# VectorE copies the last 256 of a head's 1280 turned probability columns, ScalarE the first 1024

## Chip, cores and metric

One Trainium2 chip, one core. The metric is the device time of one launch in microseconds, the median of the runs. The kernel computes one layer of a small language model in fp32.

## What is computed

The reference, cut to what matters here (8 sequences of 512 tokens, width 256, 16 heads of 64 with 4 key and value heads, one layer):

```python
h = gelu(codebook[x] @ W1 + b1) @ W2 + b2
y = layernorm(h)
q = rotate(y[..., 128:] @ Wq); k = y[..., 128:] @ Wk; v = y[..., :128] @ Wv
att = q @ k.T / 8 + exp(alibi_log_slopes)[head] * (pos_q - pos_k), masked to pos_q >= pos_k
e = exp(att - max(att)); att = e / (1 + sum(e))
h = h + (att @ v) @ Wo
y = layernorm(h)
h = h + (gelu((y @ U1) @ V1 + c1) @ U2) @ V2 + c2
```

## The kernel before, in words

The first part (`token_table`) computes the token layers for all 2048 codebook rows once and stores them as a table. The second part (`layer`) gathers the rows of each batch and does attention and the feed-forward layers. It is written out by hand for each engine: five instruction streams that meet at semaphores, each in the order of its code.

The attention runs in slots, one head per slot, `s` from 0 to 127 and then some slots to drain; a batch has 16 slots. In slot `s`, head `s` is scored on TensorE in three pieces (`scores`, L940: 512 columns, 384 and 128, then 256), because causal masking leaves a triangle of 512 + 384 + 256 + 128 = 1280 columns. VectorE adds the mask, scales, and takes the least value of a row, one instruction for each of the four query blocks (`least_of`, L727 to L737, the tile `least`; the text calls them the minima). ScalarE applies the exponential with the sums of rows (`exps`, L603). In the next slot VectorE inverts the sums (`invert`, L739) and GpSimd scales the probabilities (`normalize`, L573). With a lag of two slots, TensorE turns the head's probabilities with ten 128x128 transposes into three banks of PSUM (`turn`, L954, into `turn_ps`), ScalarE copies them to SBUF in one instruction (`move`, L610 to L614, into `turned_sb`, two buffers), and every second slot TensorE multiplies two heads' turned probabilities with the values (`values`, L964). There is one `turn_ps`, so the next head's transposes wait until the copy is done.

The order in `turn_ps` is that of `K_AT`: key block 0 at columns 0 to 511, block 1 at 512 to 895, block 3 at 896 to 1023, block 2 at 1024 to 1279. The last 256 columns fill half of the third bank.

Other work is placed in the slots by `first(s)` and `second(s)`, L406 and L419: q in every even slot, k in every fourth; in slots 3 to 6 of a batch the output projection of the batch before (`w`, 24 products each); in slot 7 the turning of the next batch's normalized rows (`x`), in slots 10 and 11 its values (`v`); in slots 10 and 12 the normalized rows of the batch before (`y`) and its feed-forward layers in a burst (`f`, `g`), in slot 15 their last product (`d`). The operands of most products are split into a high and a low half: ScalarE copies the high half out of PSUM (`high`), VectorE subtracts it for the low one (`low`). The norms of rows lie on VectorE (`norm_front`, `norm_back`), in slots 3, 5, 7 and 9. VectorE's order in a slot is: inversion, first three minima, low halves of q or k, fourth minimum, low half of the output of two heads every second slot, then the rest. TensorE's scores use two banks in turn, so that the third piece waits for the first minimum, and the next slot's second piece for the fourth (`ring_opened`, L833).

Of the kernel before, what the change touches and what calls it, by code (L numbers as in the profile page):

```python
# [9 lines left out]
ACT = mybir.ActivationFunctionType  # L10
# [13 lines left out]
TRI = T * (NT + 1) // 2  # L24
# [4 lines left out]

Q_AT = {3: 0, 0: 512, 2: 640, 1: 1024}  # L30
K_AT = {0: 0, 1: 512, 3: 896, 2: 1024}

Q_ORDER = (3, 2, 0, 1)
UNITS = ((3,), (2, 0), (1,))
# [363 lines left out]
ALL = B * HEADS  # L398
# [63 lines left out]
def layer(nc, part, env):  # L462
# [4 lines left out]
    def sem(name):  # L467
        return part.enter_context(nc.semaphore(name))

    def sb(name, shape, dt=F32):  # L470
# [32 lines left out]
    k_full, k_high, k_low = sem("k_full"), sem("k_high"), sem("k_low")  # L503
    scored, biased, exped, recip_done, normed = (sem("scored"), sem("biased"), sem("exped"), sem("recip_done"),
                                                 sem("normed"))
    turned, moved, valued = sem("turned"), sem("moved"), sem("valued")
    o_high, o_low = sem("o_high"), sem("o_low")
    w_full, h_added = sem("w_full"), sem("h_added")
    u_full, u_high, u_low = sem("u_full"), sem("u_high"), sem("u_low")
# [36 lines left out]
    with nc.Block() as block:  # L546
# [54 lines left out]
        @block.scalar  # L601
        def _(act):
            def exps(s, m):  # L603
                q = Q_ORDER[m]
                act.wait_ge(biased, NT * s + m + 1)
                at = probs[:, s % P_RING, Q_AT[q]:Q_AT[q] + P * (q + 1)]
                act.activation(at, at, ACT.Exp, bias=least[:, s % P_RING, q:q + 1], scale=-1.0,  # L607
                               accum_out=sums[:, s % P_RING, q:q + 1]).then_inc(exped, 1)

            def move(s):  # L610
                act.wait_ge(turned, s + 1)
                if s >= 2:
                    act.wait_ge(valued, s - 1)
                act.activation(turned_sb[:, s % 2, :], turn_ps, ACT.Copy).then_inc(moved, 1)  # L614

            def high(kind, n, m):
                if kind == "q":
                    act.wait_ge(q_full, n + 1)
                    for e in range(2):
                        s = 2 * n + e  # L620
                        if s >= 4:
                            act.wait_ge(scored, len(UNITS) * (s - 3))
                        at = slice(e * D, (e + 1) * D)
                        act.activation(q_both[at, s % 4, :], a_of("q", n, 0)[at, :], ACT.Copy).then_inc(q_high, 1)  # L624
                if kind == "k":
                    act.wait_ge(k_full, n + 1)
                    if n >= 2:
                        act.wait_ge(scored, len(UNITS) * REP * (n - 1))
                    act.activation(k_hi[:, n % 2, :], a_bank, ACT.Copy).then_inc(k_high, 1)
                if kind == "x":  # L630
                    act.wait_ge(x_full, KD * n + m + 1)
                    if m == 1 and n >= 1:
                        act.wait_ge(v_full, 2 * n)
                    act.activation(pos_hi[:, n % 2, :] if m == 0 else tok_hi[:, :], a_of("x", n, m), ACT.Copy)\
                        .then_inc(x_high, 1)
                if kind == "y":
                    act.wait_ge(y_full, KD * n + m + 1)
                    if m == 0 and n >= 1:
                        act.wait_ge(d_full, 2 * n)
                    act.activation(y_hi[:, m, :], y_bank[m], ACT.Copy).then_inc(y_high, 1)  # L640
                if kind == "u":
                    act.wait_ge(u_full, n + 1)
                    act.activation(rank_both[:, :], c_bank, ACT.Copy).then_inc(u_high, 1)
                if kind == "f":
                    e = KF * n + m
                    act.wait_ge(ff_full, e + 1)
                    if e >= FF_RING:
                        act.wait_ge(ff_used, e - FF_RING + 1)
                    act.activation(ff[:, e % FF_RING, :], bank(RING_NO[kind, n, m] % 2), ACT.Gelu_apprx_tanh, bias=g["c1_col"][:, m:m + 1])\
                        .then_inc(ff_made, 1)  # L650
                if kind == "g" and m == KF - 1:
                    act.wait_ge(ff_used, KF * (n + 1))
                    act.activation(z_hi, c_bank, ACT.Copy).then_inc(z_high, 1)  # L653

            def o_part(p):
                act.wait_ge(valued, 2 * p + 2)
                if p >= O_RING:
                    act.wait_ge(w_full, NT * ((p - O_RING) // PAIRS + 1))
                act.activation(o_hi[:, p % O_RING, :], o_bank, ACT.Copy).then_inc(o_high, 1)  # L659

            for use in opening:
                high(*use)
            for s in range(SLOTS):
                if 1 + LAG <= s < ALL + 1 + LAG:
                    move(s - 1 - LAG)
                for use in first(s):
                    high(*use)
                for m in range(NT - 1):
                    if s < ALL:
                        exps(s, m)  # L670
                if (s - LAG) % 2 == 0 and 2 + LAG <= s <= ALL + LAG:
                    o_part((s - 2 - LAG) // 2)
                if s < ALL:
                    exps(s, NT - 1)
                for use in second(s):
                    high(*use)

        @block.vector
        def _(dve):
# [25 lines left out]
            def norm_back(name):  # L705
# [18 lines left out]
                                            ALU.subtract, ALU.mult)  # L724
                ins.then_inc(xn_done, 1)

            def least_of(s, m):  # L727
                q = Q_ORDER[m]
                at = slice(Q_AT[q], Q_AT[q] + P * (q + 1))
                unit = RING_NO["s", s, UNIT_OF[q]]  # L730
                if s >= P_RING:
                    dve.wait_ge(turned, s - P_RING + 1)
                dve.wait_ge(scored, len(UNITS) * s + UNIT_OF[q] + 1)
                dve.tensor_tensor_reduce(out=probs[:, s % P_RING, at],  # L734
                                         in0=bank(unit % 2)[:, UNIT_AT[q]:UNIT_AT[q] + P * (q + 1)],
                                         in1=causal[:, at], scale=slope[:, s % HEADS:s % HEADS + 1], scalar=3e38,
                                         op0=ALU.add, op1=ALU.min, accum_out=least[:, s % P_RING, q:q + 1]).then_inc(biased, 1)  # L737
# [62 lines left out]
            for s in range(SLOTS):  # L800
                i, j = divmod(s, HEADS)
                if 1 <= s <= ALL:
                    invert(s - 1)
                if s < ALL:
                    least_of(s, 0)
                    least_of(s, 1)
                    least_of(s, 2)
                for use in first(s):
                    low(*use)
                if s < ALL:  # L810
                    least_of(s, 3)
                if (s - LAG) % 2 == 0 and 2 + LAG <= s <= ALL + LAG:
                    o_rest((s - 2 - LAG) // 2)
                for use in second(s):
                    low(*use)
                if i + 1 < B and j == 3:
                    norm_front(("x", i + 1))
                if i + 1 < B and j == 5:
                    norm_back(("x", i + 1))
                if i >= 1 and j == 5 + LAG:  # L820
                    norm_front(("y", i - 1))
                if i >= 1 and j == 7 + LAG:
                    norm_back(("y", i - 1))

        @block.tensor
        def _(pe):
# [127 lines left out]
            def turn(s):  # L954
                pe.wait_ge(normed, s + 1)
                if s >= 1:
                    pe.wait_ge(moved, s)
                for k in range(NT):
                    for q in range(k, NT):
                        mm = pe.transpose(turn_ps[:, K_AT[k] + P * (q - k):K_AT[k] + P * (q - k + 1)],  # L960
                                          probs[:, s % P_RING, Q_AT[q] + P * k:Q_AT[q] + P * (k + 1)], ident[:, :])
                mm.then_inc(turned, 1)

            def values(s):  # L964
                b, n = divmod(s, HEADS)
                if n == 0:
                    pe.wait_ge(v_kept, 2 * b + 2)
                if s >= 2:
                    pe.wait_ge(o_low, s // 2)
                pe.wait_ge(moved, s + 2)  # L970
                for k in range(NT):
                    for e in range(2):
                        rows = slice(e * D, (e + 1) * D)
                        mm = pe.matmul(o_bank[rows, P * k:T], v_sb[:, b % 2, k, n // REP, :],  # L974
                                       turned_sb[:, (s + e) % 2, K_AT[k]:K_AT[k] + T - P * k],
                                       start=k == 0, stop=k == NT - 1, skip_group_check=True, tile_position=(0, e * D))
                mm.then_inc(valued, 2)
# [50 lines left out]
```

## Time and profile before

| | |
|---|---|
| median of 3 runs | 1024.96 us (1024.83 to 1025.38) |
| profiled execution | 1025.75 us, span 1023.9 us |
| mean granted TensorE clock | 0.963 |
| busy: TensorE products, weight loads | 883.8 us, 681.8 us |
| busy: VectorE, ScalarE, GpSimd | 648.4 us, 700.5 us, 630.8 us |
| ScalarE's copies of turned probabilities | 128, 157.7 us |

The span reaches from the first to the last instruction; the profiled execution's own time has another 1.85 us around it. Durations of instructions are taken from that one execution, so a sum of them is set against its own time. An instruction's row can give the idle time of its engine ahead of it and what ended it, in brackets. Of two instructions on one engine the second can start before the first is over, so durations and distances between starts differ.

### The profile page before, as it was taken

What the parts mean: (1) busy time and instruction counts of PE and PEld (TensorE: products, weight loads), DVE (VectorE), ACT (ScalarE), POOL (GpSimd) and SP (SyncE); (2) the same over time, 40 slices, a digit from 0 to 9 for tenths busy, and PEclk for the clock granted to TensorE, in tenths of its full rate; (3) what the DMA queues carried; (4) which work ended last, traced back from release to release, by engine and by line L of the source; (5) the groups of instructions that cost most, each with busy time, mean ns of one, the idle gap of its engine ahead of it and who ended that gap; (6) DMA issues with size and microseconds to landing.
All of it is one profiled execution on the core that took longest, in us unless ns stands there. A gap on an engine that the chain in (4) does not pass through costs nothing.

```text
span 1023.9 us, 17066 instructions
## 1 busy us (share of the span) xinstructions
PE 883.8 (86%) x5616; PEld 681.8 (67%) x5616; DVE 648.4 (63%) x2000; ACT 700.5 (68%) x1564; POOL 630.8 (62%) x599
## 2 busy tenths in 40 slices
PE   6999369999888997899888979899889988998776
PEld 5898246768656775578657855686567765786563
DVE  4566377777837776476747784778457774667321
ACT  5332067996768777786788677867687777878713
POOL 6000249898747966586748774787569674868420
PEclk9999679999999999999999999999899999999997
DMA  9200100000000000000001000000000000000000
GB/s 259 49 21 21 42 21 1 2 12 12 1 1 21 22 1 1 12 30 1 1 1 43 1 1 1 27 16 1 1 21 22 1 1 1 22 1 1 1 21 21
DMA packets 13782, 18.89 MB, mean 18 GB/s; under 512 B 2320, under 2 KB 11696, under 8 KB 13696
## 3 DMA queue, kind: packets, MB, share of 16 engines
q1 hardware_dynamic: 11088, 10.62, 3.3%
q0 software_dynamic: 2608, 7.18, 2.7%
q8 instruction: 46, 0.75, 0.3%
q14 instruction: 40, 0.33, 0.1%
HBM read 11.51 MB, written 6.29 MB: 17 GB/s over the span
## 4 chain that ended last, share of the span: by engine, by line
PE 47%; DVE 15%; ACT 11%; issue 10%; POOL 5%; DMA 0%; DVEq 0%; POOLq 0%; ACTq 0%
PE ps L846 14%; PE ps L974 8%; PE ps L960 8%; ACT probs L607 6%; PE ps L950 5%; DVE probs L734 4%; PE ps L951 4%; PE ps L930 3%; POOL probs L577 3%; PE ps L924 2%; DVE q_both L751 2%; ACT turned_sb L614 2%; POOL h L565 1%; DVE xn L723 1%; PE ps L925 1%
## 5 line engine op out<-in xcount | busy, mean ns | idle before, releaser
L577 POOL TENSOR_SCALAR probs<-probs,recip 128x512 f32<-128x512 f32 (+3 forms) x512 | 546.2, 1084 | 220.7 <-DVE recip L743 220.3
L734 DVE CUSTOM_DVE_ANT_0 probs<-ps,causal,slope 128x512 f32<-128x512 f32 (+3 forms) x512 | 259.5, 547 | 62.4 <-PE ps L951 56.9
L607 ACT ACTIVATE probs<-probs,least 128x512 f32<-128x512 f32 (+3 forms) x512 | 282.0, 553 | 24.6 <-DVE least L734 20.1
L614 ACT ACTIVATE turned_sb<-ps 128x1280 f32<-128x1280 f32 x128 | 157.7, 1232 | 115.1 <-PE ps L960 114.9
L950 PE MATMUL ps<-k_hi,q_both 128*128 128x512 f32 (+3 forms) x512 | 185.5, 362 | 25.8 <-DVE least L734 23.0
L974 PE MATMUL ps<-turned_sb,v_sb 128*64 128x512 f32 (+3 forms) x1024 | 152.0, 438 | 23.1 <-ACT turned_sb L614 23.1
L960 PE MATMUL ps<-ident,probs 128*128 128x128 f32 x1280 | 167.1, 279 | 3.9 <-POOL probs L577 3.7
L951 PE MATMUL ps<-k_lo,q_both 128*128 128x512 f32 (+3 forms) x512 | 153.9, 326 | 0.0
L960 PEld LDWEIGHTS ps<-ident,probs 128*128 128x128 f32 x1280 | 148.8, 145 | 5.7 <-POOL probs L577 5.2
L974 PEld LDWEIGHTS ps<-turned_sb,v_sb 128*64 128x64 f32 x1024 | 73.1, 136 | 111.1 <-issue 96.5
L950 PEld LDWEIGHTS ps<-k_hi,q_both 128*128 128x128 f32 x512 | 98.0, 191 | 71.5 <-DVE least L734 47.7
L951 PEld LDWEIGHTS ps<-k_lo,q_both 128*128 128x128 f32 x512 | 98.6, 192 | 4.5
L607 ACT ACTIVATION_READ_ACCUMULATOR probs<-probs,least 128x1 f32 x512 | 96.2, 188 | 0.0
L624 ACT ACTIVATE q_both<-ps 64x512 fp32r<-64x512 f32 x128 | 75.4, 589 | 26.2 <-PE ps L846 24.7
L751 DVE TENSOR_TENSOR q_both<-ps,q_both 64x512 fp32r<-64x512 f32 x128 | 88.1, 689 | 7.8 <-ACT q_both L624 4.1
L846 PE MATMUL ps<-wo_hi,o_hi 128*128 128x256 f32 x224 | 62.6, 280 | 0.0
L846 PE MATMUL ps<-wo_lo,o_hi 128*128 128x256 f32 x224 | 62.6, 279 | 0.0
L846 PE MATMUL ps<-wo_hi,o_lo 128*128 128x256 f32 x224 | 62.5, 279 | 0.0
L243 ACT ACTIVATE hid<-ps,b_col 128x512 f32<-128x512 f32 x32 | 22.0, 688 | 57.0 <-PE ps L367 56.8
L792 DVE TENSOR_TENSOR o_lo<-ps,o_hi 128x512 fp32r<-128x512 f32 x64 | 44.2, 690 | 22.7 <-ACT o_hi L659 22.6
L783 DVE TENSOR_TENSOR y_lo<-ps,y_hi 128x512 fp32r<-128x512 f32 x8 | 5.5, 691 | 81.4 <-ACT y_hi L653 81.4
L580 POOL MEMSET minus_half<- 128x4 f32 x1 | 0.1, 101 | 90.5 <-POOLq L147 90.5
(163 smaller groups left out, 1515.1 us busy)
## 6 DMA issues: line engine op xcount, KB each, us to landing
out_dram<-h SPq DMA_DIRECT2D x7, 512.0 KB, 2.9
rows<-in_L_tok_codebook_dram SPq DMA_DIRECT2D x4, 512.0 KB, 8.5
token_table<-made SPq DMA_DIRECT2D x8, 256.0 KB, 2.3
w_f<-in_L_tok_W_dram SPq DMA_DIRECT2D x2, 512.0 KB, 6.4
w_f<-in_L_tok_W_dram SPq DMA_DIRECT2D x4, 256.0 KB, 8.4
wo_f<-in_L_attn_Wo_dram POOLq DMA_DIRECT2D x1, 1024.0 KB, 10.4
wq_f<-in_L_attn_Wq_dram POOLq DMA_DIRECT2D x1, 512.0 KB, 7.2
v_f<-in_L_ffn_V_dram POOLq DMA_DIRECT2D x2, 256.0 KB, 7.5
```

Of the source, the lines that this page charges most:

```text
L577: ins = pool.tensor_scalar(at, at, recip[:, s % P_RING, q:q + 1], None, ALU.mult)
L607: act.activation(at, at, ACT.Exp, bias=least[:, s % P_RING, q:q + 1], scale=-1.0, accum_out=sums[:, s % P_RING, q:q + 1]).then_inc(exped, 1)
L614: act.activation(turned_sb[:, s % 2, :], turn_ps, ACT.Copy).then_inc(moved, 1)
L624: act.activation(q_both[at, s % 4, :], a_of("q", n, 0)[at, :], ACT.Copy).then_inc(q_high, 1)
L734: dve.tensor_tensor_reduce(out=probs[:, s % P_RING, at], in0=bank(unit % 2)[:, UNIT_AT[q]:UNIT_AT[q] + P * (q + 1)], in1=causal[:, at], sc ...
L751: dve.tensor_tensor(q_both[to, s % 4, :], a_of("q", n, 0)[at, :], q_both[at, s % 4, :].bitcast(F32), ALU.subtract).then_inc(q_low, 1)
L792: dve.tensor_tensor(o_lo[:, p % O_RING, :], o_bank, o_hi[:, p % O_RING, :].bitcast(F32), ALU.subtract)\
L846: mm = pe.matmul(dst, w, x, start=n == 0, stop=n == len(parts) - 1)
L950: pe.matmul(dst, w, k_hi[:, slot, 0:P * (q + 1)], start=True, stop=False)
L951: mm = pe.matmul(dst, w, k_lo[:, slot, 0:P * (q + 1)], start=False, stop=True)
L960: mm = pe.transpose(turn_ps[:, K_AT[k] + P * (q - k):K_AT[k] + P * (q - k + 1)], probs[:, s % P_RING, Q_AT[q] + P * k:Q_AT[q] + P * (k + 1 ...
L974: mm = pe.matmul(o_bank[rows, P * k:T], v_sb[:, b % 2, k, n // REP, :], turned_sb[:, (s + e) % 2, K_AT[k]:K_AT[k] + T - P * k], start=k == ...
```

## The change

ScalarE's copy ends at column 1024. VectorE gets a copy of the other 256 columns, with a semaphore of its own, `moved_rest`. It stands in VectorE's stream between the inversion and the first minimum of slot `s`, for head `s - 3`, and waits, as ScalarE's copy does, for that head's transposes and for the buffer. TensorE's transposes wait for both copies; the value products wait for the second one ahead of their third block (key block 2).

```diff
+REST_AT = 1024
...
-                act.activation(turned_sb[:, s % 2, :], turn_ps, ACT.Copy).then_inc(moved, 1)
+                act.activation(turned_sb[:, s % 2, 0:REST_AT], turn_ps[:, 0:REST_AT], ACT.Copy).then_inc(moved, 1)
...
+            def move_rest(s):
+                dve.wait_ge(turned, s + 1)
+                if s >= 2:
+                    dve.wait_ge(valued, s - 1)
+                dve.tensor_copy(turned_sb[:, s % 2, REST_AT:TRI], turn_ps[:, REST_AT:TRI]).then_inc(moved_rest, 1)
...
                 if 1 <= s <= ALL:
                     invert(s - 1)
+                if 1 + LAG <= s < ALL + 1 + LAG:
+                    move_rest(s - 1 - LAG)
                 if s < ALL:
                     least_of(s, 0)
...
                     pe.wait_ge(moved, s)
+                    pe.wait_ge(moved_rest, s)
...
                 pe.wait_ge(moved, s + 2)
                 for k in range(NT):
+                    if k == 2:
+                        pe.wait_ge(moved_rest, s + 2)
```

VectorE's stream at the start of a slot (L741 and L743 are the inversion, L734 the minima), before:

```order
L741 TENSOR_SCALAR recip<-sums 128x4 [waits exped]
L743 RECIPROCAL recip<-recip 128x4 [waits v_step]
L734 ISA probs,least<-ps,causal,slope 128x512 [waits scored,turned]
L734 ISA least 128x1
L734 ISA probs,least<-ps,causal,slope 128x384 [waits scored,turned]
```

and with the change, where these lines are L748, L750 and L741:

```order
L748 TENSOR_SCALAR recip<-sums 128x4 [waits exped]
L750 RECIPROCAL recip<-recip 128x4 [waits v_step]
L732 COPY turned_sb<-ps 128x256 [waits valued,turned]
L741 ISA probs,least<-ps,causal,slope 128x512 [waits scored,turned]
L741 ISA least 128x1
L741 ISA probs,least<-ps,causal,slope 128x384 [waits scored,turned]
```

The copy is one more instruction between the reciprocal and the first minimum; everything else on VectorE keeps its order.

TensorE's stream at the value products of an even slot, the third scores and the transposes behind them, with the change:

```order
L986 MATMUL ps<-turned_sb,v_sb 64x512 [waits moved,o_low]
L986 MATMUL ps<-turned_sb,v_sb 64x512
L986 MATMUL ps<-turned_sb,v_sb 64x384 x2
L986 MATMUL ps<-turned_sb,v_sb 64x256 [waits moved_rest]
L986 MATMUL ps<-turned_sb,v_sb 64x256
L986 MATMUL ps<-turned_sb,v_sb 64x128 x2
L959 MATMUL ps<-k_hi,q_both 128x256 [waits biased]
L960 MATMUL ps<-k_lo,q_both 128x256
L970 MATMUL ps<-ident,probs 128x128 [waits moved_rest,moved,normed]
```

Nothing moved on TensorE; two of its instructions have one wait more, and the third pair of value products has one at all.

## Rows read from the trace of the kernel before

**Rows 1.** The page: busy time, share of the span and instructions of each engine.

```profile
PE 883.8 (86%) x5616; PEld 681.8 (67%) x5616; DVE 648.4 (63%) x2000; ACT 700.5 (68%) x1564; POOL 630.8 (62%) x599
```

**Rows 2.** Busy time by stretch: us, each engine, granted clock, DMA.

```profile
core 0: us, PE busy (x) PEld busy (x) DVE busy (x) ACT busy (x) POOL busy (x), PEclk, DMA share, GB/s
226.00:335.00 109.00, 96.65 (x626) 73.37 (x626) 73.21 (x238) 82.62 (x189) 76.65 (x71) 0.98 0.03 11
444.00:554.00 110.00, 97.40 (x628) 73.50 (x626) 73.97 (x239) 83.19 (x189) 77.50 (x73) 0.98 0.03 11
482.00:502.00 20.00, 15.72 (x100) 10.82 (x98) 17.93 (x57) 16.04 (x39) 15.71 (x15) 0.98 0.00 1
```

**Rows 3.** Timeline of slots 5 and 7: start, duration, instruction, idle before and releaser.

```profile
463.81 1.24 ACT L614 ACTIVATE turned_sb<-ps 128x1280 f32<-128x1280 f32 x1 [2.49 <-PE ps L960]
464.37 0.75 DVE L734 CUSTOM_DVE_ANT_0 probs<-ps,causal,slope 128x512 f32<-128x512 f32 x1 [0.57 <-PE ps L951]
...
478.65 0.75 DVE L734 CUSTOM_DVE_ANT_0 probs<-ps,causal,slope 128x512 f32<-128x512 f32 x1 [0.94 <-PE ps L951]
```

**Rows 4.** The chain of waits, slots 7 to 10: start, time on it, what.

```profile
482.80 0.69 DVE tok_lo L760
...
493.98 1.66 DVE xn L723 x4
...
500.04 0.49 ACT y_hi L640
...
501.16 0.69 DVE y_lo L776
```

**Rows 5.** Timeline: who waits for the first minimum in slots 3, 8, 10, 15.

```profile
450.74 0.39 PE L950 MATMUL ps<-k_hi,q_both 128*128 128x256 f32 x1 [0.81 <-DVE least L734]
...
486.44 0.72 ACT L607 ACTIVATE probs<-probs,least 128x512 f32<-128x512 f32 x1 [0.69 <-DVE least L734]
...
496.67 0.72 ACT L607 ACTIVATE probs<-probs,least 128x512 f32<-128x512 f32 x1 [0.85 <-DVE least L734]
...
538.74 0.38 PE L950 MATMUL ps<-k_hi,q_both 128*128 128x256 f32 x1 [0.43 <-DVE least L734]
```

**Rows 6.** Timeline: who waits for ScalarE in slots 2 and 14.

```profile
443.79 0.22 DVE L741 TENSOR_SCALAR recip<-sums 128x4 f32<-128x4 f32 x1 [1.08 <-ACT probs L607]
...
445.02 0.65 PE L974 MATMUL ps<-turned_sb,v_sb 128*64 128x512 f32 x2 [0.72 <-ACT turned_sb L614]
...
532.18 0.17 DVE L741 TENSOR_SCALAR recip<-sums 128x4 f32<-128x4 f32 x1 [2.05 <-ACT probs L607]
```

**Rows 7.** Groups by line and shape: busy us, mean ns of one, idle before.

```profile
L614 ACT ACTIVATE turned_sb<-ps 128x1280 f32<-128x1280 f32 x128 | 157.7, 1232 | 115.1 <-PE ps L960 114.9
...
L659 ACT ACTIVATE o_hi<-ps 128x512 fp32r<-128x512 f32 x64 | 38.2, 598 | 8.6 <-PE ps L974 7.1
...
L303 DVE CAST hid_hi<-hid 128x512 fp32r<-128x512 f32 x32 | 13.7, 427 | 32.0 <-ACT hid L243 24.1 <-issue 7.7
...
L773 DVE TENSOR_TENSOR h<-ps,h 128x256 f32<-128x256 f32 x28 | 11.9, 424 | 40.8 <-PE ps L846 40.8
...
L765 DVE COPY v_sb<-ps 128x512 f32<-128x512 f32 x16 | 11.1, 691 | 11.9 <-PE ps L846 11.7
...
L339 DVE CAST wq_hi<-rot 128x1024 fp32r<-128x1024 f32 x1 | 0.7, 685 | 0.0
```

**Rows 8.** Timeline at the end of slot 3.

```profile
454.08 0.64 PEld L960 LDWEIGHTS ps<-ident,probs 128*128 128x128 f32 x6 [0.24 <-POOL probs L577]
454.08 0.42 DVE L773 TENSOR_TENSOR h<-ps,h 128x256 f32<-128x256 f32 x1 [2.19 <-PE ps L846]
...
454.42 0.42 DVE L696 BATCH_NORM_STATS2 stats<-h 128x6 f32<-128x256 f32 x1
```

**Rows 9.** Busy time by stretch, behind the wait for `y_lo`, batches 3 and 6.

```profile
500.00:506.00 6.00, 4.10 (x21) 4.02 (x22) 2.32 (x7) 1.65 (x4) 3.94 (x3) 0.72 0.00 0
829.00:834.00 5.00, 3.05 (x22) 2.82 (x22) 2.80 (x6) 2.01 (x3) 3.62 (x3) 1.00 0.00 0
```

More of the change, by code:

```diff
@@ L505, in layer @@
                                                  sem("normed"))
-    turned, moved, valued = sem("turned"), sem("moved"), sem("valued")
+    turned, moved, moved_rest, valued = sem("turned"), sem("moved"), sem("moved_rest"), sem("valued")
     o_high, o_low = sem("o_high"), sem("o_low")
```

## The prediction

> **What bounds the kernel now.** First I read the share of busy time: TensorE is busy for 86% of the span and no other engine for 70% [rows 1], so each stage has to be asked which wait ends last. Next come the stretches by batch: a batch of 16 slots takes 109 us, and the stretch from 226 holds the same 626 matrix products and 0.98 of the clock as the one from 444 [rows 2]. I number slots as the code does, `s % 16`, and look at one such period, 444 to 554 us. Third, the chain of waits and the timeline of that period. Three kinds of slots come out.
>
> Kind A, slots 4 to 7, 11, 12 and 0: TensorE is the bound. ScalarE waits for the transposes (2.49 us before its copy) and VectorE for the next scores (0.57 and 0.94 us) [rows 3]. The scores come out of TensorE 0.56 us behind the end of the transposes, since 464.37 follows 463.81.
>
> Kind B, slots 8, 9, 10, 3 and 15: VectorE is late. In slots 8 and 10 ScalarE waits 0.69 and 0.85 us for the first minimum, and the chain runs over VectorE from `tok_lo` at 482.80 to `y_lo` at 501.16, with ScalarE on it only for short ends such as the 0.49 us of `y_hi`, never with its copy [rows 4, 5]. VectorE is busy for 17.9 of the 20 us from 482 to 502 [rows 2]. In slots 3 and 15 TensorE waits for the first minimum as well, 0.81 and 0.43 us [rows 5].
>
> Kind C, slots 2 and 14: ScalarE is late. VectorE waits 1.08 us for the last exponential of slot 1 and 2.05 for that of slot 13, and TensorE 0.72 us for ScalarE's copy before the value products of slot 2 [rows 6].
>
> **The change, part by part.** There are 128 heads, so 128 copies change and 128 are added.
>
> *ScalarE's copy shrinks from 1280 to 1024 columns.* It takes 1232 ns now; a copy of 512 columns from PSUM by the same engine takes 598 ns [rows 7]. The slope is (1232 - 598) / 768 = 0.826 ns a column, so 256 columns are worth 0.21 us, 27 us of busy time in all. Only the slots of kind C can use it.
>
> *VectorE gets a copy of 256 columns.* The nearest row is the addition of 256 columns from PSUM, 424 ns; what follows it starts 0.34 us behind its start (454.08 to 454.42) [rows 7, 8]. I take 0.34 us as what one copy puts into VectorE's queue, and some 0.42 us as its own duration, 54 us of busy time. Upper end: no overlap with the next instruction, 0.42. Lower end: the rate of VectorE's copies between SBUF tiles, 427 ns for 512 columns and 685 for 1024 [rows 7], which is 0.50 ns a column, thus 298 ns for 256 and 0.22 less the same overlap of 0.08. I don't take the lower end, since VectorE's copy out of PSUM, `v_sb`, takes 691 ns for 512 columns [rows 7].
>
> The Trainium skill (VectorE: DVE Perf Modes, "Why PSUM operands drop a tier") says that an fp32 operand in PSUM keeps VectorE at one element a cycle; the rows of 691 and 427 ns agree, and without that rule the sum below would be +4.6 us. The same page ("The DRAIN you can't avoid") has the next operation start only when the pipe is empty, a few cases aside, which would charge 0.42 us and give +10.3; the start 0.34 us behind a 424 ns instruction [rows 8] speaks for the smaller price.
>
> *The copy stands between the inversion and the first minimum of each slot.* GpSimd's scaling starts from the reciprocal, which stays ahead of the copy. Behind the copy on VectorE are four minima, for which ScalarE's exponentials wait, and the first of which also frees the bank of TensorE's third scores; then the low halves of q, k and o. It waits for the transposes of three slots back. TensorE issues them before the scores that the first minimum needs, so the wait by itself holds nothing up. In kind A the copy starts with ScalarE's, at 463.81, and is over at 464.23, before the minimum could start at 464.37: cost nothing. The margin is 0.14 us, and that is the cover to watch.
>
> *TensorE's two new waits.* The transposes need the copy of the head before, which VectorE ends early in the same slot; the value products need it before their third block, when it ended earlier than ScalarE's larger part. Both cost nothing.
>
> *Kind B, slots 8 to 10.* Three copies lie on the chain from `tok_lo` to `y_lo` [rows 4]: 3 x 0.34 = 1.02 us a batch. ScalarE's 0.21 us don't come off, because it waits there anyway.
>
> *Kinds C and B, slots 14 to 3.* Slot 14 gains 0.21 us. In slot 15 the minimum moves by 0.34, net +0.13, and TensorE carries that through slot 0. In slot 1 k's copy on ScalarE waits for TensorE, so the new 0.34 is mostly hidden; slot 2 gives back some 0.1, as its minima now release TensorE later. In slot 3 another 0.34 delays the third scores and the 24 products behind them, but the transposes behind those waited 0.24 us for GpSimd [rows 8], which takes up some 0.2. What reaches slot 4 is about +0.17.
>
> A full batch thus loses 1.02 + 0.17 = 1.2 us. Six batches (1 to 6) have both stretches: +7.2. Batch 0 has no feed-forward work behind it; there two or three copies around slots 6 and 7 count and the slots of kind C give a little back, +0.5. Batch 7 has no next batch to normalize; I give it two copies less one 0.21, +0.6 with its slot 15. The last three heads' copies on ScalarE, with nothing else beside them, give back 0.2. The sum is 7.2 + 0.5 + 0.6 - 0.2 = **+8.1 us**, on the profiled 1025.75 us: 1033.9. The median of the runs is 0.8 lower, so I forecast **1033.1 us**.
>
> **TensorE's clock.** After its wait for `y_lo` TensorE lost half its clock in batch 3 (granted clock 0.72 over 500 to 506 us, which is 1.2 instead of 2.4 GHz for 3.4 of the 6 us), but none of it at the same place in batch 6 (1.00 over 829 to 834) [rows 9]. In 3.4 us at half clock up to 1.7 us are lost. TensorE now idles longer ahead of that point, so batch 6 may fall too, while others may escape as everything moves by some microseconds. I add nothing and put 1.7 us for each such stretch into the range.
>
> **The rivals.** *Faster:* VectorE is idle for 375 us (1023.9 - 648.4) [rows 1], and its copies fall into it; what stays is ScalarE's 0.21 us in slots 2 and 14 of 8 batches, -3.4 us, 1021.6. For it: VectorE's waits for scores in kind A [rows 3]. It decides if VectorE stands idle for 0.34 us or more before the first minimum in slots 3, 8 to 10 and 15; there others wait for it instead [rows 4, 5]. 7%. *No change:* the copies are late in slots 8 to 10, but TensorE makes it up in slots 11 to 13. Against: its work there starts only with `y_lo` [rows 4]. About +1 us, 1026. 5%. *Much slower:* in kind A the copy isn't over when the scores are, for instance because it starts later than ScalarE's or the two reads of PSUM slow each other. From 0.14 us more it decides; 0.2 us in six slots of eight batches are +10 on top, 1043. Against: VectorE's 256 columns from PSUM take 424 ns on the mean of 28 [rows 7] and 0.42 us where a matrix product and a weight load start with them [rows 8]. 8%. On that case the Trainium skill (PSUM — Partial Sum Buffer, "Specifications (TRN2)") says that the two engines read PSUM at full rate as long as they don't meet in one bank, and here VectorE's columns lie in a bank of their own; no run yet shows it for this copy. *It doesn't do what it says:* the order of instructions shows the copy and its waits in place, so this has no chance.
>
> **How the numbers follow.** Main case 80%, rivals 7, 5 and 8. Its own bounds: 0.22 us a copy gives 3 x 0.22 + 0.04 = 0.7 a batch and +4.6 in all, 1029.6 (1025.75 + 4.6 - 0.8); 0.42 gives 1.26 + 0.25 = 1.5 and +10.3, 1035.3. A stretch of clock less at the low end and two more at the high end make 1027.9 to 1038.7. I give 1028.0 to 1038.5; the faster and the much slower rival and half of the one without change lie outside. A measurement here can tell about 0.2%, 2 us. Faster 7%, same 6%, slower 87%.
>
> **What would show it.** VectorE's copy near 420 ns x128, ScalarE's near 1020; ScalarE's waits for the first minimum up by 0.3 us in slots 8 and 10; the stretch from `tok_lo` to `y_lo` longer by about 1.0 us in each full batch; each full batch 1.2 us longer than the 109 now; in kind A VectorE still waiting for scores, 0.1 us or more. Wrong would be a batch less than 0.4 us longer, or a copy that the scores wait behind in kind A.

## The result and the profile after

The changed kernel takes 1037.13 us (median of 4 runs, 1035.27 to 1038.3) against 1025.17 for the kernel before beside it: a ratio of 1.011, 95% interval 1.0088 to 1.0133. It is slower, by 12 us where 8.1 were forecast; the time lies inside the range. The profiled execution took 1038.3 us, its span 1036.5, 12.6 more than before, at a mean granted clock of 0.954 (0.963 before).

The page's busy times and the groups by line and shape of the changed kernel (busy us, mean ns of one, idle before it and releaser) answer to [rows 1, 7]:

```profile
PE 895.0 (86%) x5616; PEld 690.0 (67%) x5616; DVE 684.6 (66%) x2128; ACT 677.5 (65%) x1564; POOL 630.5 (61%) x599
...
L615 ACT ACTIVATE turned_sb<-ps 128x1024 f32<-128x1024 f32 x128 | 130.3, 1018 | 120.1 <-PE ps L970 120.1
...
L741 DVE CUSTOM_DVE_ANT_0 probs<-ps,causal,slope 128x512 f32<-128x512 f32 x128 | 95.2, 744 | 7.1 <-PE ps L960 4.6
...
L732 DVE COPY turned_sb<-ps 128x256 f32<-128x256 f32 x128 | 52.7, 412 | 18.5 <-PE ps L970 18.3
```

The two copies cost what was forecast, 1018 and 412 ns. But TensorE has the same 5616 products and is busy 11 us longer. Products don't grow; a slower clock makes them longer. So the second view is the busy time by stretch (columns as in [rows 2]): two batches of the changed kernel, each from the inversion in slot 15 to that of the next batch, and two short windows inside the second.

```profile
321.00:432.00 111.00, 98.92 (x630) 74.77 (x629) 77.85 (x254) 80.14 (x191) 76.78 (x71) 0.97 0.03 11
432.00:543.00 111.00, 98.50 (x626) 74.66 (x625) 77.38 (x252) 79.28 (x187) 76.80 (x71) 0.97 0.03 11
...
436.00:439.00 3.00, 3.00 (x15) 3.00 (x15) 0.94 (x3) 0.00 (x0) 1.61 (x2) 0.50 0.13 44
...
508.00:510.00 2.00, 2.00 (x10) 2.00 (x11) 0.47 (x1) 0.00 (x0) 0.26 (x1) 0.50 0.00 0
```

The last number but two is the granted clock; a batch of before has 96.65 us of TensorE in 109 at 0.98 [rows 2], these have 98.5 to 98.9 in 111 at 0.97. From 436 to 439 us, in slots 15 and 0, and from 508 to 510, behind the wait for `y_lo`, it is 0.50, which is 1.2 of 2.4 GHz. Reading such windows of half a microsecond through whole traces gives the stretches at half clock. Over the five batches 2 to 6 the kernel before has 17.0 us of them in four batches, all at slots 11 and 12, which I call slot 11 below. The changed kernel has 34.0 us: 27.2 at slot 11, in three stretches of 6.8 us and two of 3.4, and 6.8 more at slots 15 and 0, in two stretches of 3.4 (at 436 and 658 us; a third is in batch 7, at 880) where before had none.

What TensorE did ahead of 436 us, from its timeline (start, duration, instruction, idle before it):

```profile
433.33 0.38 PE L959 MATMUL ps<-k_hi,q_both 128*128 128x256 f32 x1 [0.65 <-DVE least L741]
435.39 0.39 PE L855 MATMUL ps<-v_hi,y_hi 128*128 128x256 f32 x1 [0.85 <-DVE h L795]
...
544.69 0.39 PE L959 MATMUL ps<-k_hi,q_both 128*128 128x256 f32 x1 [0.65 <-DVE least L741]
546.75 0.39 PE L855 MATMUL ps<-v_hi,y_hi 128*128 128x256 f32 x1 [0.85 <-DVE h L795]
```

It waited 0.65 us for the first minimum (0.43 before, [rows 5]) and 0.85 for the addition to `h` (0.85 before). One batch later the waits are the same to 0.01 us, and there the clock stayed full. The same waits lose the clock or don't.

The chain of waits from `tok_lo` to `y_lo` (start, time on it, what) answers to [rows 4]:

```profile
488.25 0.69 DVE tok_lo L767
...
498.84 0.08 DVE tmp L709
498.95 0.17 DVE tmp L711
499.14 0.25 DVE tmp L713
499.42 0.17 DVE guess L715
499.62 1.67 DVE xn L724 x4
...
507.10 0.69 DVE y_lo L783
507.84 1.65 PE ps L855 x6
```

From 488.25 to 507.84 are 19.59 us. Before, TensorE took up the same work 19.10 us behind the start of `tok_lo` (501.90 after 482.80). So the stretch grew by 0.49 us, not 1.02. TensorE's wait for `y_lo` at its end, from both timelines, is the same:

```profile
501.90 0.58 PE L846 MATMUL ps<-wv_hi,tok_hi 128*128 128x256 f32 x1 [2.30 <-DVE y_lo L776]
...
507.84 0.58 PE L855 MATMUL ps<-wv_hi,tok_hi 128*128 128x256 f32 x1 [2.31 <-DVE y_lo L783]
```

What grew are the waits ahead of it, the last for VectorE's low half of q: 0.82 us before and 1.09 after.

Here stand the copies themselves, and kind A's (timeline):

```profile
439.02 1.03 ACT L615 ACTIVATE turned_sb<-ps 128x1024 f32<-128x1024 f32 x1 [3.42 <-PE ps L970]
439.02 0.42 DVE L732 COPY turned_sb<-ps 128x256 f32<-128x256 f32 x1 [1.08 <-PE ps L970]
439.69 0.75 DVE L741 CUSTOM_DVE_ANT_0 probs<-ps,causal,slope 128x512 f32<-128x512 f32 x1 [0.25 <-PE ps L960]
...
491.07 0.41 DVE L732 COPY turned_sb<-ps 128x256 f32<-128x256 f32 x1
491.39 0.74 DVE L741 CUSTOM_DVE_ANT_0 probs<-ps,causal,slope 128x512 f32<-128x512 f32 x1
492.18 0.72 ACT L608 ACTIVATE probs<-probs,least 128x512 f32<-128x512 f32 x1 [0.97 <-DVE least L741]
...
502.61 0.72 ACT L608 ACTIVATE probs<-probs,least 128x512 f32<-128x512 f32 x1 [0.92 <-DVE least L741]
```

In kind A the copy ends ahead of the scores and VectorE still waits 0.25 us for them: the cover holds. In slots 8 and 10 ScalarE waits 0.97 and 0.92 us for the first minimum, 0.28 and 0.07 more than in [rows 5].

### The profile page after: what moved, and what is told of

It reads as the page before. It is cut to its first block, busy times and chain, and to the rows that moved or that the text cites. A ratio compares the mean times of both kernels' runs of the same rounds, so it can differ in the third digit from the quotient of the medians.

```text
span 1036.5 us, 17320 instructions
## 1 busy us (share of the span) xinstructions
PE 895.0 (86%) x5616; PEld 690.0 (67%) x5616; DVE 684.6 (66%) x2128; ACT 677.5 (65%) x1564; POOL 630.5 (61%) x599
## 4 chain that ended last, share of the span: by engine, by line
PE 42%; DVE 14%; POOL 11%; issue 11%; ACT 10%; DMA 0%; DVEq 0%; POOLq 0%; ACTq 0%
PE ps L855 13%; POOL probs L578 8%; PE ps L986 7%; PE ps L970 6%; ACT probs L608 5%; PE ps L959 4%; DVE probs L741 4%; PE ps L960 3%; PE ps L939 3%; POOL h L566 3%; DVE q_both L758 2%; PE ps L933 2%; DVE xn L724 1%; PE ps L934 1%; DVE stats L697 1%
## 5 line engine op out<-in xcount | busy, mean ns | idle before, releaser
L741 DVE CUSTOM_DVE_ANT_0 probs<-ps,causal,slope 128x512 f32<-128x512 f32 (+3 forms) x512 | 258.8, 546 | 28.1 <-PE ps L960 24.4
L615 ACT ACTIVATE turned_sb<-ps 128x1024 f32<-128x1024 f32 x128 | 130.3, 1018 | 120.1 <-PE ps L970 120.1
L970 PE MATMUL ps<-ident,probs 128*128 128x128 f32 x1280 | 171.9, 284 | 4.1 <-POOL probs L578 4.1
L970 PEld LDWEIGHTS ps<-ident,probs 128*128 128x128 f32 x1280 | 152.8, 148 | 6.0 <-POOL probs L578 5.5
L732 DVE COPY turned_sb<-ps 128x256 f32<-128x256 f32 x128 | 52.7, 412 | 18.5 <-PE ps L970 18.3
```

The costliest lines, as they stand in the source:

```text
L615: act.activation(turned_sb[:, s % 2, 0:REST_AT], turn_ps[:, 0:REST_AT], ACT.Copy).then_inc(moved, 1)
L732: dve.tensor_copy(turned_sb[:, s % 2, REST_AT:TRI], turn_ps[:, REST_AT:TRI]).then_inc(moved_rest, 1)
L741: dve.tensor_tensor_reduce(out=probs[:, s % P_RING, at], in0=bank(unit % 2)[:, UNIT_AT[q]:UNIT_AT[q] + P * (q + 1)], in1=causal[:, at], sc ...
```

## Two theories

**Theory 1:** the copies put some 0.5 us a batch into VectorE's path, and most of the 12 us is TensorE at half its clock behind waits that have become a little longer. **Theory 2:** the copies and the waits for them are the cost, and the clock is incidental. A test needs a kernel whose clock stays full while its waits stay as they are. So I gave TensorE products whose results nobody reads, in the places where it waits for VectorE:

```diff
+            def fill(s, n):
+                pe.wait_ge(biased, NT * s + 3)
+                for _ in range(n):
+                    pe.matmul(bank(RING_NO["s", s, 1] % 2)[:, 0:DIM], tok_hi[:, 0:P], g["wv_hi"][:, :], start=True, stop=True,
+                              skip_group_check=True)
...
                 for use in second(s):
+                    if s >= HEADS and s < ALL:
+                        if use == ("y", s // HEADS - 1, 1):
+                            fill(s, 7)
+                        if use[0] == "v" and use[2] == 0:
+                            fill(s, 16)
+                        if use[0] == "d" and use[2] == 1:
+                            fill(s, 7)
                     product(*use)
```

## Experiments

Each ran in several rounds against the kernel before, whose median was 1025.96 us beside e1 to e4, 1025.41 beside e5 to e8 and 1025.14 beside e9 to e11.

**e1: the kernel before, with the products.** The edit is the one above.

> The kernel before, with matrix products added whose results nobody reads, on TensorE: in slot 10 of each batch 7 of 256 columns ahead of the second product of y and 16 ahead of the first of v, in slot 15 another 7 ahead of the second d product. They stand where TensorE waits for VectorE, so that it doesn't stand idle there. Theory 1 (most of what the change cost is TensorE at half its clock behind such waits; a stretch of 3.4 us costs up to 1.7 us): the half-clock stretches at slots 11 and 12 go, 6 of 3.4 us and two more of 6.8 us, and the kernel gains 5 to 12 us, to 1013 to 1020 us. Theory 2 (the clock is incidental, the copies on VectorE's path are the cost): the products lie in idle time, no gain, 1023 to 1027 us.

Measured: 1018.4 us, ratio 0.9922 (0.9905 to 0.994). The kernel before gains 7.6 us from 30 useless products a batch.

**e2: the changed kernel, with the products.** The same edit.

> The changed kernel with the same added products as in the run before it. Theory 1: the change costs only what it puts into VectorE's path, 0.3 to 0.5 us a batch and 3 to 4 us in all, so this lies 3 to 5 us above the kernel before with the same products (about 1017 to 1024 us), and the half-clock stretches at slots 15 and 0 of batches 3, 5 and 7 are gone. Theory 2: the distance stays at 12 us, about 1036 us.

Measured: 1020.71 us, ratio 0.9955 (0.9937 to 0.9972). The 12 us between the kernels have shrunk to 2.3, a little under the 3 to 5 expected; the runs of each scatter over some 4 us. Two batches of e1 and then of e2, by stretch:

```profile
427.00:535.00 108.00, 99.38 (x660) 75.93 (x658) 73.35 (x238) 82.58 (x189) 76.96 (x72) 1.00 0.03 11
535.00:643.00 108.00, 99.39 (x659) 75.84 (x657) 73.38 (x237) 82.61 (x189) 77.09 (x72) 1.00 0.04 11
```

```profile
427.00:535.00 108.00, 99.07 (x656) 75.29 (x655) 77.41 (x251) 79.27 (x189) 76.75 (x71) 1.00 0.04 11
535.00:643.00 108.00, 99.05 (x657) 75.31 (x656) 77.43 (x251) 79.29 (x188) 76.82 (x71) 1.00 0.03 11
```

The clock is 1.00 in both, and the batches repeat to under 0.1 us (one of e1's apart), which makes them a ruler. The table has the time from the start of VectorE's reciprocal in slot 15 to that of the next batch, read from the timelines, for batches 2 to 6, and how much of each is at half clock:

```
kernel                     batches, us                            half clock, us
before                     109.22 109.24 109.22 110.40 107.88     3.4 3.4 3.4 6.8 0
changed                    110.60 111.36 110.55 111.31 110.55     6.8 6.8 6.8 6.8 6.8
e1  before, products       107.81 107.84 107.83 108.07 107.89     none
e2  changed, products      108.32 108.32 108.33 108.33 108.37     none
e3  ScalarE's part alone   109.75 108.77 109.74 109.19 108.74     6.8 3.4 6.8 3.4 3.4
e5  slots 8-10, products   108.32 108.32 108.65 108.34 108.34     none
e7  slots 2, 14, products  107.21 107.27 107.22 107.21 107.17     none
e9  slots 2, 14            109.42 109.36 109.33 109.32 109.33     6.8 6.8 6.8 6.8 6.8
e10 slot 14, products      107.23 107.22 107.24 107.23 107.24     none
e11 late, products         109.70 109.69 109.70 109.68 109.66     none
```

The changed kernel's 111.3 are one stretch of 3.4 at slots 15 and 0 and one at slot 11; its 110.6 one of 6.8 at slot 11. The kernel before has one batch without half clock, the last, and its 107.88 us are e1's 107.89: with the clock full, the products themselves neither cost nor save anything. Against 107.83 and 108.33 a stretch of 3.4 us costs 1.4 us at slot 11, one of 6.8 us 2.2 to 2.6, and the ones at slots 15 and 0 another 1.6 (111.36 - 108.32 - 1.4). In the five batches together the changed kernel is 8.4 us longer than before (554.4 against 546.0): 2.2 from the copies (541.7 in e2 against 539.4 in e1) and 6.2 from the clock.

Laid slot by slot, e1 and e2 show where the direct price lies (the time from the reciprocal of the slot before to that of the slot named, one batch):

```
slot                  15    0     8     9     10    11    others
e1                    5.34  4.97  8.01  4.53  5.69  7.97
e2                    5.13  5.17  8.00  4.89  5.53  8.26  within 0.03, slots 3 and 4 together
```

Slot 15 gains 0.21 from ScalarE's shorter copy in slot 14, slot 0 gives 0.20 of it back, slots 1 to 7 and 12 to 14 are even, and slots 9 to 11 lose 0.36 - 0.16 + 0.29 = 0.49.

**e3: ScalarE's half alone.** Nobody copies the last 256 columns; they hold the zeros written at the start. Against the changed kernel:

```diff
+            pool.memset(turned_sb[:, :, REST_AT:TRI], 0.0).then_inc(start, 1)
...
-                if 1 + LAG <= s < ALL + 1 + LAG:
-                    move_rest(s - 1 - LAG)
...
-                    pe.wait_ge(moved_rest, s)
...
-                    if k == 2:
-                        pe.wait_ge(moved_rest, s + 2)
```

> The half of the change that is ScalarE's alone: it copies 1024 columns, and nobody copies the last 256 of the turned probabilities, which stay as the zeros written at the start (so the part of the value products of key block 2 that they hold is left out). Prediction's step: slots 2 and 14 gain 0.21 us each in 8 batches, -3.4 us, about 1021.5 us. The changed kernel less this one is the price of VectorE's copies. Rival: with ScalarE's copy over earlier the rest lies elsewhere, no gain, 1025 us. Theory 1 allows a spread of 2 us about either by clock stretches that come or go.

Measured: 1023.62 us, ratio 0.9971 (0.9959 to 0.9984), a gain of 2.3. Of its three batches with one stretch of 3.4 us two take 108.75 and one 109.19, where those of before take 109.22. The direct gain is 0.21 a batch, in the step to slot 15 (5.35 to 5.14), half of the prediction's 0.42. The other 0.26 of the two shorter batches lie in the steps to slots 11 to 13, and there the half-clock stretch has another place: in batch 3 it starts at 502.0 us, 0.9 behind TensorE's first product after the wait for `y_lo` (501.11), and in the kernel before at 501.0, 0.9 ahead of it (501.90). The five batches together have 23.8 us at half clock against 17.0 and take 546.2 us against 546.0, so in this trace the gain lies outside them. So a shorter copy doesn't by itself make for a better clock.

**e4 and e11: the copy behind the third minimum,** without and with the products.

```diff
                 if 1 <= s <= ALL:
                     invert(s - 1)
-                if 1 + LAG <= s < ALL + 1 + LAG:
-                    move_rest(s - 1 - LAG)
                 if s < ALL:
                     least_of(s, 0)
                     least_of(s, 1)
                     least_of(s, 2)
+                if 1 + LAG <= s < ALL + 1 + LAG:
+                    move_rest(s - 1 - LAG)
```

> The changed kernel with VectorE's copy behind the third minimum of its slot instead of ahead of the first. Theory 2 (the copy ahead of the first minimum, for which TensorE and ScalarE wait in slots 3, 8, 10 and 15, is the cost): most of the 12 us go, 1027 to 1030 us. Theory 1: the place in the slot moves the time only by its part in the path, 2 to 4 us, and the rest by whether the half-clock stretches at slots 15 and 0 are still there: 1031 to 1036 us. If the transposes or value products now wait for it in slots 4 to 7, it is slower than the changed kernel, 1040 us.

Measured: 1035.37 us, ratio 1.0081 (1.0063 to 1.0099). The gain of theory 2 isn't there. But theory 1's reason wasn't right either: the stretches at slots 15 and 0 are gone, and it is as slow all the same. e11 separates the two.

> VectorE's copy behind the third minimum, with the added products, so that the clock is full and only the path counts. The trace without products had the transposes and value products wait for the copy (19.0 and 18.2 us), and its batch without a half-clock stretch took 109.5. If those waits are the price: 109.3 to 109.7 us a batch, 1.0 to 1.4 above the changed kernel's 108.33, 1028 to 1031 us. Rival (the place costs nothing once the clock is full): 108.3, 1021.

Measured: 1033.22 us, ratio 1.0073 (1.0058 to 1.0087); a batch 109.70, as expected, the time 2 us above what I made of it. Groups by line and shape of e11:

```profile
L970 PE MATMUL ps<-ident,probs 128*128 128x128 f32 x1280 | 163.0, 275 | 23.2 <-DVE turned_sb L732 19.0 <-POOL probs L578 3.9
...
L986 PEld LDWEIGHTS ps<-turned_sb,v_sb 128*64 128x64 f32 x1024 | 66.7, 136 | 120.8 <-issue 70.6 <-DVE turned_sb L732 40.1
```

The transposes now wait 19.0 us for VectorE's copy and the weight loads of the value products 40.1 (6.3 in e2). Here the clock is full and the waits are the price, 1.37 us a batch. So theory 2 names a real cost, of this place and not of the changed kernel's.

**e5: VectorE copies in slots 8 to 10 alone,** with the products. `rest_at` gives the column from which VectorE copies a head; in the other slots ScalarE copies all 1280 and nobody waits for VectorE's copy.

```diff
+RESTS = {8: 1024, 9: 1024, 10: 1024}
+
+
+def rest_at(t):
+    s = t + 1 + LAG
+    return RESTS.get(s % HEADS, TRI) if s < ALL else TRI
...
-                act.activation(turned_sb[:, s % 2, 0:REST_AT], turn_ps[:, 0:REST_AT], ACT.Copy).then_inc(moved, 1)
+                act.activation(turned_sb[:, s % 2, 0:rest_at(s)], turn_ps[:, 0:rest_at(s)], ACT.Copy).then_inc(moved, 1)
```

> VectorE copies the last 256 columns only in slots 8, 9 and 10 of a batch; in the other slots ScalarE copies all 1280 as before. With the added products of the first two runs, so that the clock is full. Full batches there took 107.83 us (before, with products) and 108.33 (changed kernel, with products). Prediction's step (three copies on the chain from tok_lo to y_lo cost 3 x 0.34): a batch 1.02 us longer than 107.83, 108.85. Theory 1 as read from the traces (that stretch grew by 0.49 only, and slots 14 to 3 net nothing): 108.3. Rival: slots 8 to 10 hide it and the 0.5 us come from slots 14 to 3 and kind A: 107.9.

Measured: 1019.48 us, ratio 0.994 (0.9924 to 0.9956); a batch 108.32 us. These three slots carry the whole 0.49.

**e6: the split at column 512,** with the products.

```diff
-REST_AT = 1024
+REST_AT = 512
...
-                    if k == 2:
+                    if k == 1:
                         pe.wait_ge(moved_rest, s + 2)
```

> The changed kernel with the added products and the split at column 512: VectorE copies 768 columns, ScalarE 512 (the value products wait for VectorE's ahead of their second block). VectorE's copy by the slope of its rows out of PSUM (412 ns at 256, 691 at 512 for v_sb) about 0.97 us, ScalarE's about 0.6. If what a copy puts ahead of the first minimum is all that counts, slots 8 to 10 cost 3 x 0.55 more than at 1024 (a batch of 109.9), and in the slots 4 to 7, 11, 12 and 0 the copy ends 0.4 us behind the scores, which adds up to 7 x 0.4 = 2.8: 110 to 112.8 us a batch, 1032 to 1052 us in all. If VectorE's own length of queue decides nothing in those slots: about 109.9 a batch, 1032.

Measured: 1069.23 us, ratio 1.0422 (1.0404 to 1.044), beyond both expectations. VectorE's 768 columns take 946 ns, as forecast. In its timeline the copy now outlasts what it hid behind:

```profile
565.60 0.60 ACT L615 ACTIVATE turned_sb<-ps 128x512 f32<-128x512 f32 x1 [3.14 <-PE ps L970]
565.60 0.96 DVE L732 COPY turned_sb<-ps 128x768 f32<-128x768 f32 x1
566.47 0.74 DVE L741 CUSTOM_DVE_ANT_0 probs<-ps,causal,slope 128x512 f32<-128x512 f32 x1
```

The first minimum starts as soon as the copy lets it, 0.87 us behind, with no wait for scores. Batches take 113.65 and 114.93 us by turns, with one and two half-clock stretches of 3.4 us that are there in spite of the products. That is the mechanism of the prediction's much slower rival, brought about by size, but it isn't what makes e6 slow. A batch of 113.65 us is 5.3 longer than e2's, and the steps that begin with the reciprocals of the slots of kind A have only 0.7 of that (0.4 us a slot were expected, 2.8 in all). Slots 8, 9 and 10 have 1.7, as expected (3 x 0.55), slots 3 and 15 have 1.9, with the half-clock stretch in slot 3, and slots 1, 2 and 14 have 0.9. By this count a lost cover in kind A costs some 0.1 us a slot.

**e8: the changed kernel with products at slot 15 alone.**

```diff
                     if s >= HEADS and s < ALL:
+                        if use[0] == "d" and use[2] == 1:
+                            fill(s, 7)
```

> The changed kernel with added products at slot 15 alone (7 ahead of the second d product), none in slot 10. Theory 1: the half-clock stretches at slots 15 and 0 (three in the changed kernel) go and those at slots 11 and 12 stay, at 3.4 or 6.8 us: 1037 less 3 x 1.4 to 1.7, about 1032. If the length at slots 11 and 12 alternates because of what happens at slots 15 and 0, as act_short's trace without any at 15 and 0 speaks against, all would be 3.4 long: 1029. Rival: only the wait itself counts, no change, 1037.

Measured: 1030.96 us, ratio 1.0056 (1.0041 to 1.0071). That lies between the 1032 and the 1029 expected. Seven products a batch are worth 6 us, and not by the stretches at slots 15 and 0 alone: over batches 2 to 6 those at slot 11, where nothing was added, fell from 27.2 to 20.4 us, four of 3.4 and one of 6.8. The windows of its trace over slots 15 and 0, and then behind `y_lo`:

```profile
435.00:440.00 5.00, 5.00 (x34) 3.46 (x34) 4.13 (x12) 2.83 (x4) 4.09 (x5) 1.00 0.31 105
506.00:510.00 4.00, 3.84 (x18) 3.50 (x16) 2.19 (x7) 1.09 (x2) 2.78 (x3) 0.57 0.00 0
```

The place that was filled keeps its clock, and the one that wasn't loses it.

**e9, e7, e10: the idea of the change where it has room.** VectorE waits 1.08 us in slot 2 and 2.05 in slot 14 for the last exponential [rows 6]. There, ahead of the inversion, it can copy for nothing: 256 columns in slot 2, 768 in slot 14, and none elsewhere. e9 is this alone, e7 has the products too, and e10 the products and slot 14 only. `rests(t)` is the number of VectorE's copies up to head t.

```diff
+RESTS = {2: 1024, 14: 512}
...
+                if 1 + LAG <= s < ALL + 1 + LAG and rest_at(s - 1 - LAG) < TRI:
+                    move_rest(s - 1 - LAG)
                 if 1 <= s <= ALL:
                     invert(s - 1)
-                if 1 + LAG <= s < ALL + 1 + LAG:
-                    move_rest(s - 1 - LAG)
...
-                    if k == 2:
-                        pe.wait_ge(moved_rest, s + 2)
+                    if k == 1 and rests(s + 1) > rests(s - 1):
+                        pe.wait_ge(moved_rest, rests(s + 1))
```

> VectorE copies only where it waits for an exponential anyway, ahead of the inversion: the last 256 columns in slot 2 and the last 768 in slot 14; else ScalarE copies all. With the added products. If ScalarE's copy is on the path in those two slots, as the prediction said: slot 2 gains up to 0.21 us and slot 14 up to 0.6 us, a batch of 107.0 to 107.4 instead of 107.83, 1012 to 1016 us. If slot 15, where TensorE waits for the first minimum, or slot 0 takes it back: 107.6 to 107.8, 1016 to 1018.

Measured for e7: 1010.64 us, ratio 0.9858 (0.9838 to 0.9878), the fastest here; a batch 107.21, 0.62 under e1's.

> VectorE copies only in slots 2 (256 columns) and 14 (768 columns), ahead of the inversion, without the added products. Direct gain as with the products: 0.62 us a batch (107.83 to 107.21), 5 us in all. Theory 1: which half-clock stretches come decides the rest: with the same ones as the kernel before 1020 us, with all at 3.4 us 1018, with three more at slots 15 and 0 1025; TensorE waits shorter in slot 15, so I expect none there: 1018 to 1022. Rival (the products gave the gain and the copies none): 1025.

Measured for e9: 1022.72 us, ratio 0.997 (0.9957 to 0.9982), just outside the 1018 to 1022 expected. All five batches have 6.8 us at half clock at slot 11, where before had 3.4 in three of them, 6.8 in one and none in one. Of 5 us of work saved, 2.4 arrive. And TensorE's waits ahead of that point are those of the kernel before: 0.83 us for the low half of q (0.82 there), and for `y_lo`

```profile
500.81 0.58 PE L863 MATMUL ps<-wv_hi,tok_hi 128*128 128x256 f32 x1 [2.31 <-DVE y_lo L791]
```

So theory 1 holds for where the time goes, and not for its last clause: longer half-clock stretches at slot 11 need no longer waits. Whether the longer ones do it in the changed kernel stays open.

> As the run with copies in slots 2 and 14 and the added products, but without the one in slot 2. If the prediction's gain of ScalarE's shorter copy in slot 2 is real, a batch is 0.1 to 0.2 us longer than 107.21. If slot 2 gives nothing, as its shift of zero from slot 2 to slot 4 in the traces with products says, the batch stays at 107.2 and the time within 1 us of 1010.6.

Measured for e10: 1012.25 us, ratio 0.9868 (0.9852 to 0.9883). The batch stays at 107.23: slot 2 gives nothing. (With its copy the reciprocal of slot 3 comes 0.68 us earlier, 5.08 after 5.76, and the next step gives that back.) The 1.6 us to e7 lie outside the full batches (batch 7 takes 102.55 us against 100.43, with 3.4 us at half clock in it).

## Why the prediction came out as it did

The sign and the side of the range are right, by terms of which most were off in size.

- **Slots 8 to 10, 1.02 us a batch:** 0.49 measured (e5, and e2 against e1). The price of one copy was nearly right: the next instruction starts 0.32 us behind it (491.07 to 491.39), but it starts 0.09 us behind the start of the reciprocal where the minimum started 0.12 behind, so the queue grows by 0.29 to 0.30 (e1 and e2), where I took 0.34. Three are 0.88, and the operation ahead of slot 9's reciprocal takes 0.24 us where it took 0.18. What I didn't foresee is that 0.45 comes back ahead of slot 10: the four small operations of the normalization behind `guess` ran 1.31 us from the first to `xn` in e1 and 0.86 in e2. Why is open, see below.
- **Slots 14 to 3, +0.17 a batch:** 0.00. The step slot 14, -0.21, is there (5.34 to 5.13), and slot 15's +0.34 was +0.20 by slot 0. The rest that I worked out for slots 1 to 3 is nothing: slot 2's copy isn't on the path (e10), and of slot 3's nothing reaches slot 5, where I let 0.2 of 0.34 hide: the weight loads of that slot's transposes wait 0.62 us for GpSimd in e2 and 0.24 in e1.
- **Kind A at nothing:** right. Slots 5 to 7 and 12 to 14 of e1 and e2 agree to 0.02 us, VectorE still waits for scores, and where that wait is gone, in e6, it costs some 0.1 us a slot and not the rival's 0.2. TensorE's two new waits at nothing: nearly, 6.4 us of the weight loads' idle time over all 128 heads are put down to the copy, and no slot grew for it.
- **Batches 0 and 7:** batch 7's +0.6 is +0.08 with the clock full (101.25 and 101.33). Batch 0's +0.5 can only be estimated. From its first reciprocal to that of slot 15 it takes 72.77 us before and 74.42 after, with 6.9 and 10.2 us of half clock in it; in e1, which has before's instructions there, it takes 73.86 us, with 10.2 too. So with as much half clock on both sides the change costs some 0.6 us (74.42 - 73.86), and 1.1 are the clock. From slot 15 of batch 0 to slot 15 of batch 7 the direct cost is 3.0 us (748.99 us in e2 against 745.99 in e1), where the terms for batches 1 to 7 made 7.8.
- **TensorE's clock at nothing, 1.7 us a stretch in the range:** this is the step that failed. From slot 15 of batch 0 to slot 15 of batch 7 after is 10.7 us longer than before; 3.0 are direct and 7.7 are the clock. Batch 0 adds 1.6, of which by the estimate above 1.1 are the clock. The price of one stretch was about right (1.4 to 1.6 us), and that batch 6 might fall as well; that more could come at another place, slots 15 and 0, was not in it, nor that the one at slot 11 could double. Nor was it a longer wait for `y_lo` that did it, as I wrote that TensorE idles longer ahead of that point: it is 2.31 us where it was 2.30. For slot 15 I had the wait in a row (0.43 us [rows 5]) and looked only at what it delays.

The Trainium skill (TensorE: Matmul & The Clock Gate, "A second HAM failure mode: psum-queue depth-cycling") describes a kernel whose TensorE idles briefly between groups of products and whose clock swings between its two levels. The windows at 436 and 508 us, both behind waits on VectorE, and e8 agree with it. By "Terms" on the same page of the Trainium skill the penalty of such time at half clock would be half of it, as an estimate; here 17.0 us cost 6.6 in the kernel before (546.0 less e1's 539.4) and 34.0 cost 12.7 in the changed one (554.4 less 541.7), 0.37 to 0.39 of it. Part of a stretch passes while TensorE waits: the one at 501.0 us in the kernel before has 0.9 us of its 3.4 ahead of the product at 501.90.

Of the other rules cited: the two engines read PSUM side by side at full rate, 1018 and 412 ns against 1020 and 420 forecast, as PSUM — Partial Sum Buffer, "Specifications (TRN2)" in the Trainium skill has it for different banks. And VectorE's next operation starts 0.32 us behind the start of a copy of 0.41, ahead of its end: that is the case of an operation that isn't held, which "The DRAIN you can't avoid" (the Trainium skill, VectorE: DVE Perf Modes) excepts, and not the full duration that I had it charge.

So the total came within 4 us by errors of opposite sign: some 4.5 us too much for the path (8.1 against 3.0 and batch 0's 0.6), and 9 us too little for the clock (7.7 and batch 0's 1.1). That the number fell inside the range is in good part luck.

## What to carry to other kernels

Where a tuned kernel keeps TensorE near its limit, read the granted clock of every wait of TensorE's ahead of a change, those of half a microsecond too, and run kernels with and without filler products: with the clock full, batches repeat to under 0.1 us and an edit's direct price can be read off slot by slot. The fillers are themselves worth more (7.6 us) than most edits. And half of an engine's work should be moved only to where the other one stands idle on the same path (e10 and e7: one or two copies a batch, -1.3 and -1.4% with the fillers, of which the fillers alone are 0.8), not to every place alike.

## What was not expected

- The lengths of the half-clock stretches take turns in the changed kernel: 6.8 us at slot 11, then in the next batch 3.4 at slots 15 and 0 and 3.4 at slot 11, then 6.8 again, while the waits ahead of them are alike to 0.01 us. In e8, with the wait at slot 15 filled, they are 3.4 four times and 6.8 once, and in e9 6.8 each time behind the waits of the kernel before. What decides wasn't settled.
- Saving work can cost clock: e3 and e9 do less on the path than before and have more time at half clock (23.8 and 34.0 against 17.0 us in five batches).
- Four VectorE operations on 4 columns ran 0.26, 0.16, 0.44 and 0.30 us in one kernel and 0.16, 0.17, 0.23 and 0.17 in another, the same in every full batch of each. Both times GpSimd was scaling beside them; they differ in which part of its scaling they met. That it is the cause was not tried. Timelines of e1 and of e2:

```profile
598.80 0.26 DVE L708 TENSOR_TENSOR tmp<-guess 128x4 f32<-128x4 f32 x1
599.10 0.16 DVE L710 TENSOR_TENSOR tmp<-tmp,var 128x4 f32<-128x4 f32 x1
599.29 0.44 DVE L712 TENSOR_SCALAR tmp<-tmp 128x4 f32<-128x4 f32 x1
599.77 0.30 DVE L714 TENSOR_TENSOR guess<-guess,tmp 128x4 f32<-128x4 f32 x1
```

```profile
599.99 0.16 DVE L709 TENSOR_TENSOR tmp<-guess 128x4 f32<-128x4 f32 x1
600.18 0.17 DVE L711 TENSOR_TENSOR tmp<-tmp,var 128x4 f32<-128x4 f32 x1
600.38 0.23 DVE L713 TENSOR_SCALAR tmp<-tmp 128x4 f32<-128x4 f32 x1
600.65 0.17 DVE L715 TENSOR_TENSOR guess<-guess,tmp 128x4 f32<-128x4 f32 x1
```
